# Two graph convolutions: scan and store by spans of 56 columns, carries added to 128 first-end rows

**Profiler page.** One profiled execution on the slowest core, in us unless ns is written; L12 is line 12 of the kernel. 1 busy time (PEld: TensorE's weight loads), 2 busy tenths in 40 slices (PEclk: granted clock), 3 DMA queues, 4 the chain that ended last, 5 costly groups with the idle time before them and its releaser, 6 DMA issues. The chain is left out here.

```text
span 10024.9 us, 81983 instructions
## 1 busy us (share of the span) xinstructions
PE 3662.8 (37%) x18964; PEld 2902.0 (29%) x18993; DVE 5392.9 (54%) x14229; ACT 1623.3 (16%) x2927; POOL 5863.0 (58%) x5506
## 2 busy tenths in 40 slices
PE   7661773940444265442640036300331002410044
PEld 3551552520421255211640036300331002410044
DVE  8665554367787777876764387733863013100333
ACT  1440111311300133001330013200221000100011
POOL 1652677730277666776667700476376764767376
PEclk9875775555776556665575555655555555555555
DMA  1341224213422134221342213322121112211233
GB/s 42 108 117 49 76 83 70 50 30 71 85 51 51 19 62 86 51 51 18 62 85 47 51 28 72 74 51 42 39 54 27 20 17 74 58 35 20 60 69 72
DMA packets 1641667, 558.65 MB, mean 56 GB/s; under 512 B 1533910, under 2 KB 1574374, under 8 KB 1640934
## 3 DMA queue, kind: packets, MB, share of 16 engines
q1 hardware_dynamic: 1465702, 388.22, 17.9%
q0 software_dynamic: 175744, 168.14, 9.0%
HBM read 386.64 MB, written 169.27 MB: 55 GB/s over the span
## 5 line engine op out<-in xcount | busy, mean ns | idle before, releaser
L1739 POOL DMA_INDIRECT bufA<-k_h_rows,far_idx x560 | 621.0, 1109 | 1407.7 <-POOLq L104 1238.3
L1739 POOL DMA_INDIRECT hz<-k_h_rows,far_idx x1008 | 1207.2, 1198 | 307.2 <-issue 307.2
L1314 POOL DMA_INDIRECT bufA<-scanned_rows,end_idx x784 | 756.3, 965 | 495.1 <-issue 249.0
L1560 PE MATMUL psw<-ident,hz 128*96 128x128 f32 x2352 | 529.2, 416 | 1374.9 <-DVEq L1357 1374.8
L1560 PEld LDWEIGHTS psw<-ident,hz 128*96 128x96 f32 x2352 | 446.0, 198 | 1412.5 <-issue 1391.1
L999 DVE TENSOR_TENSOR_SCAN G<-same_prev,G 128x392 f32 x343 | 297.7, 955 | 1006.1 <-PEq L110 1006.1
L1573 PEld LDWEIGHTS psm<-wz,xT 96*128 96x128 f32 x4704 | 822.5, 274 | 46.9 <-issue 46.0
L1573 PE MATMUL psm<-wz,xT 96*128 96x48 f32 x4704 | 826.5, 354 | 17.9 <-ACT xT L1503 17.5
L1024 PE MATMUL psm<-ident,col 128*49 128x128 f32 (+2 forms) x12 | 5.2, 431 | 1900.7 <-DVEq L1003 1900.7
L853 POOL DMA_INDIRECT edges_by_src<-G,slot_i x392 | 382.7, 976 | 442.3 <-DVE slot_i L804 323.4
L1503 ACT COPY xT<-psw 96x512 f32<-96x512 f32 (+1 forms) x672 | 323.6, 533 | 1924.0 <-PE psw L1560 1910.1
(11 more groups left out here) (377 smaller groups left out, 11877.4 us busy)
## 6 DMA issues: line engine op xcount, KB each, us to landing
k_h_rows<-bufC SPq DMA_DIRECT2D x224, 336.0 KB
hz<-k_h_rows SPq DMA_DIRECT2D x224, 336.0 KB
bufD<-edges_by_src SPq DMA_DIRECT2D x140, 280.0 KB
hz<-low_digits_by_tile SPq DMA_DIRECT2D x28, 896.0 KB
hz<-keys_by_tile SPq DMA_DIRECT2D x28, 896.0 KB
scanned_rows<-G SPq DMA_DIRECT2D x2, 9604.0 KB
hz<-k_h_rows,far_idx POOLq DMA_INDIRECT x1008
node_rows<-G SPq DMA_DIRECT2D x28, 574.0 KB
```

Of the source, the lines that this page charges most:

```text
L1314: pool.indirect_dma_start(bufA[:, b, t, 0:HC], None, d_seg[:, :], bass.IndirectOffsetOnAxis(ap=end_idx[:, at:at + 1], axis=0)).then_inc(g[ ...
L1560: last = pe.transpose(psw[0:2 * H, q, (t % 4) * P:(t % 4 + 1) * P], hz[:, b, t, :], ident[:])
L1739: pool.indirect_dma_start(landing[b][:, t, :], None, d_kh[:, :], far).then_inc(g[b], 16)
```

**Starting point.**

| what | value |
|---|---|
| median of three runs | 10027.32 us |
| the profiled execution's own time | 10026.86 us |
| span of the profile | 10024.9 us |
| GpSimd busy | 5863.0 us (58%) |
| VectorE busy | 5392.9 us (54%) |
| TensorE busy | 3662.8 us (37%) |
| ScalarE busy | 1623.3 us (16%) |
| gather of the second convolution (L1741, 392 transfers) | 369.8 us busy, 943 ns each, 143.2 us idle before them |
| gather of segment ends, both convolutions (L1314, 784 transfers) | 756.3 us busy, 965 ns each, 495.1 us idle before them |

**Computes.**

```python
def _graph_conv(x, src, dst, w_rel, w_root, b, num_nodes):
    agg = jax.ops.segment_sum(x[src], dst, num_segments=num_nodes)
    return agg @ w_rel + x @ w_root + b
...
h = jax.nn.relu(_graph_conv(x, src, dst, w_rel1, w_root1, b1, n))
out = _graph_conv(h, src, dst, w_rel2, w_root2, b2, n)
```

**Patch.** A new phase, `conv_edges`, takes the place of `edge_step` and `segment_scan` in the two convolutions. It gathers into six landing tiles. When four chunks (56 columns) have been copied into `G`, VectorE scans these columns in 48 instructions that begin from the column before, and the span is stored. After the seventh span the carries are worked out by the transposes as before. They are no longer added in `G`: the 128 rows at which a partition's first segment ends are gathered from `scanned_rows` by one indirect transfer, added to, and put back by another. `take_order` computes the indices of these rows, `first_end`. Column 48 of `G` is zeroed and isn't scanned.

```diff
 def take_order(table, width):
...
+                    if width != W1:
+                        v.wait_ge(s["t_pos"], 1)
+                        link(v.tensor_copy(scanf[:], pos_i[:]))
+                        link(v.tensor_scalar(scanf[:], scanf[:], -65536.0, None, ALU.add))
+                        link(v.scalar_tensor_tensor(scanf[:], same_next[:], 65536.0, scanf[:], ALU.mult, ALU.add))
+                        link(v.tensor_reduce(col[:, 0:1], scanf[:], AX.X, ALU.min))
+                        link(v.tensor_scalar(col[:, 1:2], trail[:, 0:1], -65536.0, 65536.0, ALU.mult, ALU.add))
+                        link(v.tensor_tensor(col[:, 0:1], col[:, 0:1], col[:, 1:2], ALU.add))
+                        link(v.tensor_copy(first_end[:], col[:, 0:1]))
+
+                if width != W1:
+                    @block.gpsimd
+                    def _(pool):
+                        pool.iota(pos_i[:], [[1, NT]], base=0, channel_multiplier=NT).then_inc(s["t_pos"], 1)
...
+        def conv_edges(table):
+            SPAN, SLOTS = 4 * CH, 6
+            SPANS = NT // SPAN
...
+            landing = [bufA[:, 0], bufA[:, 1], hz[:, 0], hz[:, 1], hz[:, 2], hz[:, 3]]
+            fix = bufC[:, 0, 0:2, :].rearrange("p t c -> p (t c)")[:, 0:HC]
+            with nc.Block() as block:
+                @block.gpsimd
+                def _(pool):
+                    for n in range(NCH):
+                        b = n % SLOTS
+                        if n >= SLOTS:
+                            pool.wait_ge(s["k_copied"], n - SLOTS + 1)
+                        for t in range(CH):
+                            at = n * CH + t
+                            pool.indirect_dma_start(landing[b][:, t, 0:H], None, table[:, :],
+                                                    bass.IndirectOffsetOnAxis(ap=far_idx[:, at:at + 1], axis=0)).then_inc(g[b], 16)
+
+                    pool.wait_ge(s["k_stored"], SPANS * 16)
+                    pool.indirect_dma_start(fix, None, d_seg[:, :],
+                                            bass.IndirectOffsetOnAxis(ap=first_end[:, 0:1], axis=0)).then_inc(s["k_first"], 16)
+                    pool.wait_ge(s["k_fixed"], 1)
+                    pool.indirect_dma_start(d_seg[:, :], bass.IndirectOffsetOnAxis(ap=first_end[:, 0:1], axis=0),
+                                            fix, None).then_inc(s["k_put"], 16)
+                    pool.wait_ge(s["k_put"], 16)
+
+                @block.scalar
+                def _(act):
+                    for n in range(NCH):
+                        act.wait_ge(g[n % SLOTS], (n // SLOTS + 1) * (16 * CH))
+                        act.copy(G[:, n * CH:(n + 1) * CH, 0:H], landing[n % SLOTS][:, :, 0:H]).then_inc(s["k_copied"], 1)
+
+                @block.sync
+                def _(sp):
+                    for n in range(SPANS):
+                        at = slice(n * SPAN, (n + 1) * SPAN)
+                        sp.wait_ge(s["k_scan"], (n + 1) * H)
+                        sp.dma_start(tiles(d_seg)[:, at, :], G[:, at, :]).then_inc(s["k_stored"], 16)
+                    sp.wait_ge(s["k_stored"], SPANS * 16)
+
+                @block.vector
+                def _(v):
+                    link = Chain(v, s["k_chain"])
+                    link(v.memset(G[:, :, H:HC], 0.0))
+                    for n in range(SPANS):
+                        at = slice(n * SPAN, (n + 1) * SPAN)
+                        v.wait_ge(s["k_copied"], 4 * (n + 1))
+                        if n:
+                            v.wait_ge(s["k_scan"], n * H)
+                        for c in range(H):
+                            before_it = G[:, n * SPAN - 1, c:c + 1] if n else 0.0
+                            v.tensor_tensor_scan(G[:, at, c], same_prev[:, at], G[:, at, c], before_it, ALU.mult, ALU.add).then_inc(s["k_scan"], 1)
...
+                    v.wait_ge(s["k_pe"], 2)
+                    link(v.tensor_scalar(col[:, 0:H], ps[2][:, 0:H], same_prev[:, 0:1], None, ALU.mult))
+                    v.wait_ge(s["k_first"], 16)
+                    v.tensor_tensor(fix[:, 0:H], fix[:, 0:H], col[:, 0:H], ALU.add).then_inc(s["k_fixed"], 1)
...
         take_order(d_pairs, 2)
-        edge_step(d_x1)
-        segment_scan(HC, store=True)
+        conv_edges(d_x1)
         load_rows([(7, a["b1"])], [a["w_root1"], a["w_rel1"]])
         node_step("conv", d_x1, d_y1)
-        edge_step(d_y1)
-        segment_scan(HC, store=True)
+        conv_edges(d_y1)
```

More of the change, by code:

```diff
@@ L195, in gnn_kernel @@
         primer = sb("primer", [16, 4])
+        first_end = sb("first_end", [P, 1], I32)
         pair_i = dist_cw[:, :, :].rearrange("p a j -> p (a j)").bitcast(I32).rearrange("p (j a) -> p j a", a=2)
@@ L859, in take_order @@
         def take_order(table, width):
-            s = phase(nc, ["t_ld0", "t_ld1", "t_edge", "t_dve", "t_chain"],
+            s = phase(nc, ["t_ld0", "t_ld1", "t_edge", "t_dve", "t_chain", "t_pos"],
                       ["t_cp"])
@@ L1796, in edge_step, with _ @@
             end_phase(nc, s)
+        def conv_edges(table):
+            SPAN, SLOTS = 4 * CH, 6
+            SPANS = NT // SPAN
+            s = phase(nc, ["k_g0", "k_g1", "k_g2", "k_g3", "k_g4", "k_g5", "k_copied", "k_scan", "k_stored", "k_chain", "k_ends", "k_pe",
+                           "k_first", "k_fixed", "k_put"])
+            g = [s[f"k_g{n}"] for n in range(SLOTS)]
+            landing = [bufA[:, 0], bufA[:, 1], hz[:, 0], hz[:, 1], hz[:, 2], hz[:, 3]]
[42 more added lines that the diff above has]
+                            v.tensor_tensor_scan(G[:, at, c], same_prev[:, at], G[:, at, c], before_it, ALU.mult, ALU.add).then_inc(s["k_scan"], 1)
+                    v.wait_ge(s["k_scan"], SPANS * H)
+                    link(v.tensor_copy(col[:, 0:H], G[:, NT - 1, 0:H]))
+                    link(v.tensor_copy(tmp[:, 0, 0:H], lead[:, NT - 1:NT].to_broadcast([P, H])))
+                    v.sem_inc(s["k_ends"], 1)
+                    v.wait_ge(s["k_pe"], 1)
+                    link(v.tensor_copy(row[0:H, 0, :], ps[0][0:H, 0:P]))
+                    link(v.tensor_copy(row[0:H, 1, :], ps[1][0:H, 0:P]))
+                    link(v.memset(row[0:H, 2, :], 0.0))
+                    link(v.tensor_tensor_scan(row[0:H, 2, 1:P], row[0:H, 1, 0:P - 1], row[0:H, 0, 0:P - 1], 0.0, ALU.mult, ALU.add))
+                    v.sem_inc(s["k_ends"], 1)
+                    v.wait_ge(s["k_pe"], 2)
+                    link(v.tensor_scalar(col[:, 0:H], ps[2][:, 0:H], same_prev[:, 0:1], None, ALU.mult))
+                    v.wait_ge(s["k_first"], 16)
+                    v.tensor_tensor(fix[:, 0:H], fix[:, 0:H], col[:, 0:H], ALU.add).then_inc(s["k_fixed"], 1)
+                @block.tensor
+                def _(pe):
+                    pe.wait_ge(s["k_ends"], 1)
+                    pe.transpose(ps[0][0:H, 0:P], col[:, 0:H], ident[:])
+                    pe.transpose(ps[1][0:H, 0:P], tmp[:, 0, 0:H], ident[:]).then_inc(s["k_pe"], 1)
+                    pe.wait_ge(s["k_ends"], 2)
+                    pe.transpose(ps[2][:, 0:H], row[0:H, 2, :], ident[0:H, 0:H]).then_inc(s["k_pe"], 1)
+            end_phase(nc, s)
```

**Outcome.** The kernel now needs 0.74% less time.

The kernel takes 9953.66 us in the median of four runs (9941.5 to 9969.92), against 10029.33 us before (median of four runs): a ratio of 0.9926 with a 95% interval of 0.9909 to 0.9943. It is faster by 76 us, half of the 146 us that were forecast, and lies above the stated range of 9845 to 9920 us. The profiled execution took 9941.5 us, at a span of 9939.5 us; it is the shortest of the four.

What follows compares the result with a forecast made beforehand. GpSimd was taken to bound both convolutions: 90 us gained in each gap less about 15 beside the gather, net 75 each, 150 for two, less some 4 for first ends: 10027 - 146, about 9880 us, 8 in 10 between 9845 and 9920.

Steps and rivals of the forecast that it cites:

- the gap: Between a convolution's two gathers, where GpSimd waits: 33 us instead of 123, a gain of 90 per convolution.
- what bounds the stage: In the two graph convolutions near the end, GpSimd bounds the work: 392 indirect gathers before the scan, 392 after.
- The 48 scans of the last span: In the gap behind the gather: 48 scans of 56 columns, about 0.18 us each, take about 9 us.
- the last store: In the gap: one seventh of the store is left behind the gather, 5 us.
- Landing and copy: In the gap: landing of the gather and copy, 4 us.
- the small gather: In the gap, for the treatment of the carries: 4 us.
- the addition: In the gap, in place of the 49 additions of the carries (41.1 us): 0.5 us.
- the small scatter with the change of phase: At the end of the gap: 4 us for the small scatter and 6 for the change of phase.
- Finding the first-end rows: Finding the first ends adds some 4 us to the kernel.
- the price of the scans beside the gather: Six spans of scans, 54 us, slow transfers (1.73 against 1.25 us) and cost GpSimd about 15 us per convolution.
- The way to a slower kernel: Short scans cost 0.4 us each and hold GpSimd off completely: 159 against 123, about 10105 us; slower: 0.03.

**Why the gain was half of what was forecast.**

**The main cause.** The kernel became 76 us faster instead of 146 because short VectorE scans held up the gather beside which they were put, for 52 us per convolution where 15 had been allowed. The changed kernel runs 48 scans of 56 columns on VectorE one right behind the other, six times per convolution beside the gather. While it lasts, one indirect transfer of GpSimd doesn't end: in each of the twelve runs a transfer that starts 1.7 to 3.1 us after the first scan takes 7.3 to 10.2 us instead of 0.94. GpSimd issues the gather's 392 transfers one by one and sets the length of that stage, so this is 52 us of its path per convolution. With the scans beside the gather left out, and everything else in place, the kernel took 9849.49 us instead of 9953.66, 104 us less. With all the scans in place but each waiting for the end of the one before, it took 9865.71 us, and the longest transfer of the gather was 1.05 us. That is near the forecast, but by other terms: the gap behind that gather is 43 us instead of 33, and the loss within it 2 us instead of 15.

**Right: what bounds the stage, and the gap.** The forecast put the time between the two gathers at 33 us instead of 123; it measured 36. The 48 scans of the last span took 11.1 us instead of 9: a scan that takes its first value from the column before has a period of 0.23 us where one that starts from a constant has 0.17, and only the latter was estimated (0.18). Of the other terms the last store was right (5.0 us for 5); the rest came right as a sum more than one by one. Landing and copy took 2.3 us instead of 4 and the small gather 2.6 instead of 4, but the addition 1.2 instead of 0.5, and the small scatter with the change of phase 14.2 instead of 10. Finding the first-end rows was put at 4 us; its seven VectorE instructions take about 2.3 us.

**Wrong: the price of the scans beside the gather.** The forecast took the price from scans of 392 columns in an earlier stage, beside which a transfer takes 1.43 us instead of 0.95. It carried that share of lost time, 28%, over to 54 us of short scans and got 15 us per convolution. Measured were 63.7 us of scans and 52.4 us more busy time of GpSimd, 82%. The mechanism, VectorE slowing GpSimd, was right. The term was too small by 37 us per convolution, 74 us for both, as much as lies between the forecast 9880 us and the measured 9953.66. That it fits so closely is luck: smaller errors cancel, as the gap that was 3 us longer than summed and the idle time in the gather that fell by 5 us, of which the forecast had nothing. What was wrong was to take the share from scans seven times as long: beside scans of 392 columns every transfer takes half as long again, beside a run of 56 columns one transfer takes the rest of the run.

**The way to a slower kernel.** It was that short scans hold GpSimd off completely and cost 0.4 us each, for about 10105 us. Its first half nearly came true: 82% of the scans' time was lost, not all of it. The second didn't: at 0.23 us per scan the hold costs 52 us, less than the 87 us by which the gap became shorter.

**What the overlap is worth.** With one span of 392 columns, so that no scan and no store stands beside the gather and all else of the change stays, the kernel took 9948.23 us, no more than the whole change. The overlap as written returns nothing that can be measured: 50 us saved behind the gather, 52 us lost in it. The same overlap with spans of 196 columns took 9895.73 us, as transfers beside those scans last 1.05 to 1.08 us; with a wait between the short scans it took 9865.71 us.

**By the Trainium skill.** The Trainium skill, page "SBUF — State Buffer", section "Who interferes with whom", says that a VectorE instruction with two inputs in SBUF contends with a GpSimd instruction that reads SBUF. The same section says of VectorE's two-port modes that whichever engine issues first has the shared pair of ports for the whole instruction. The scans have two inputs in SBUF, and the trace agrees that the engines hinder each other: a transfer took 8.85 us beside them and 0.94 without them. A hold of one instruction doesn't describe what was measured: one transfer stood across more than 30 scans of 0.23 us, and beside scans of 196 columns, 0.46 us each, it was only 0.13 us longer.

**What stays open.** No run looked inside a transfer, so why a run of short scans holds it and a run of long ones doesn't isn't shown. Both ways that ended the hold, the wait and the longer scans, also let more time pass from one scan to the next (0.37 and 0.46 us instead of 0.23), and no run tells this from the pause or the length. Nor is length alone the rule for every operation: before the change a run of 49 additions over 392 columns, 41.1 us long and each with two tensors read, held one transfer for 39.0 us. The timeline of the kernel before shows the start of that run (18 of the 49) and the held transfer:

```profile
3350.03 15.19 DVE L1019 SCALAR_TENSOR_TENSOR G<-lead,col,G 128x392 f32 x18 [0.36 <-DVE col L1014]
...
3352.94 39.01 POOL L975 DMA_INDIRECT half_sorted<-pair,pos_i  x1 [0.31 <-issue]
```

**What to carry to other kernels.**

Before VectorE work is put beside a stage that GpSimd's indirect transfers bound, look in the trace for the longest transfer, not only the mean: a few held ones hide behind an unchanged median (944 ns with and without them). Take the price of the overlap from a row with the same operation at the same size. If short scans must run there, try a wait between them or longer scans: here the first brought 88 us and the second 58. For other operations this isn't shown, and additions over 392 columns held a transfer although they were long. Measure the parts of a change apart: here the part without the overlap brought all of the gain, and the overlap lost what it saved.

**What the runs showed of the hardware that was not expected.**

- A run of 48 scans of 56 columns without waits holds one indirect transfer of GpSimd for up to 10.2 us. In all twelve runs the held transfer ends 0.80 to 0.82 us after the last scan, nearly the 0.94 us of a whole one. A wait between the scans, which raises a span from 11.1 to 17.9 us, ends this: at most 1.05 us, although VectorE's records still cover 0.33 / 0.37 = 88% of the span.
- Beside scans of 196 columns a transfer takes 1.05 to 1.08 us, beside scans of 392 columns in earlier stages 1.42 to 1.44 us, with no scan beside it 0.94 or 0.95 us. In the records VectorE has no idle time in either case, nor in the short scans, so its busy time doesn't give the price.
- A scan of 56 columns that begins from a column in SBUF has a period of 0.23 us, one that begins from a constant 0.17 us. With 196 columns it is 0.52 us (24.94 us for 48) against 0.46: the same 0.06 us more at either length.
- The six stores of 1,372 KB beside the gather cost GpSimd nothing that is seen: its transfers stay at 0.94 us while they run.
